# Shared expert of a mixture-of-experts layer: its 704 columns cut as five blocks of 128 and a rest of 64, in place of four of 128 and two of 96

## What was changed

The 704 columns become five blocks of 128 and a rest of 64. The host lays the weights of gate and up out so that the rest's 64 gate columns and 64 up columns lie side by side: one product of 128 output rows gives both, gate in partitions 0 to 63 of a bank and up in 64 to 127. Silu writes its result to partitions 64 to 127 of `hid`, the multiplication writes to 0 to 63. The high part of the hidden values goes to partitions 0 to 63 of one tile and the low part to 64 to 127 of the same tile; the host repeats the 64 rows of the down weights, so that one matmul over all 128 partitions gives high by high plus low by high, and a second over 64 partitions gives high by low. The third chunk of the down weights is now read with 128 rows per block too.

```diff
-SBLOCKS = [(0, 128), (128, 128), (256, 128), (384, 128), (512, 96), (608, 96)]
+SBLOCKS = 6
+SFULL = SI // P
+SREST = SI - SFULL * P
+HROWS = P // 2
...
             def hidden(g, b):
-                n, m = g * NB + b, SBLOCKS[b][1]
+                n, m = g * NB + b, P if b < LAST else HROWS
                 act.wait_ge(S["g_ps"], n + 1)
                 wait(act, S["a_lo"], n - 1)
-                nc.scalar.activation(hid[0:m, b % 2, :], gate_b[b % 2][0:m, :], ACT.Silu).then_inc(S["act"], 1)
+                nc.scalar.activation(hid[P - m:P, b % 2, :], gate_b[b % 2][0:m, :], ACT.Silu).then_inc(S["act"], 1)
...
             def hidden(g, b):
-                n, m = g * NB + b, SBLOCKS[b][1]
+                n = g * NB + b
                 dve.wait_ge(S["act"], n + 1)
-                dve.wait_ge(S["u_ps"], n + 1)
-                nc.vector.tensor_tensor(hid[0:m, b % 2, :], hid[0:m, b % 2, :], up_b[b % 2][0:m, :], ALU.mult).then_inc(S["hid"], 1)
+                if b < LAST:
+                    dve.wait_ge(S["u_ps"], g * LAST + b + 1)
+                    nc.vector.tensor_tensor(hid[:, b % 2, :], hid[:, b % 2, :], up_b[b % 2][:, :], ALU.mult).then_inc(S["hid"], 1)
+                else:
+                    nc.vector.tensor_tensor(hid[0:HROWS, b % 2, :], hid[HROWS:P, b % 2, :], gate_b[b % 2][HROWS:P, :], ALU.mult).then_inc(S["hid"], 1)
                 dve.wait_ge(S["a_hi"], n + 1)
                 wait(dve, S["fc2"], n - 2)
-                nc.vector.tensor_tensor(a1[1][0:m, b % RING, :], hid[0:m, b % 2, :], a1[0][0:m, b % RING, :].bitcast(F32), ALU.subtract).then_inc(S["a_lo"], 1)
+                if b < LAST:
+                    nc.vector.tensor_tensor(a1[1][:, b % RING, :], hid[:, b % 2, :], a1[0][:, b % RING, :].bitcast(F32), ALU.subtract).then_inc(S["a_lo"], 1)
+                else:
+                    nc.vector.tensor_tensor(a1[0][HROWS:P, b % RING, :], hid[0:HROWS, b % 2, :], a1[0][0:HROWS, b % RING, :].bitcast(F32),
+                                            ALU.subtract).then_inc(S["a_lo"], 1)
...
             def first_product(g, b):
                 n = g * NB + b
-                start, m = SBLOCKS[b]
                 cols = bass.ds(g * G, G)
-                for part, dst, done, free in ((0, gate_b, "g_ps", "act"), (SI, up_b, "u_ps", "hid")):
-                    wait(pe, S[free], n - 1)
+                for part, dst, done in ((0, gate_b, "g_ps"), (SFULL * P, up_b, "u_ps")):
+                    if b == LAST and done == "u_ps":
+                        continue
+                    start = part + b * P if b < LAST else 2 * SFULL * P
+
+                    wait(pe, S["act" if done == "g_ps" and b != 1 else "hid"], n - 1)
                     for k in range(KB):
                         for i, (wn, xn_) in enumerate(((0, 0), (0, 1), (1, 0))):
-                            mm = nc.tensor.matmul(dst[b % 2][0:m, :], wsg[wn][:, k, part + start:part + start + m], h3T[xn_][:, k, cols],
+                            mm = nc.tensor.matmul(dst[b % 2][:, :], wsg[wn][:, k, start:start + P], h3T[xn_][:, k, cols],
                                                   start=(k == 0 and i == 0), stop=(k == KB - 1 and i == 2))
                     mm.then_inc(S[done], 1)
...
-                    for j, (an, wn) in enumerate(((0, 0), (0, 1), (1, 0))):
+                    for an, wn, m in ((0, 0, P), (0, 1, P), (1, 0, P)) if b < LAST else ((0, 0, P), (0, 1, HROWS)):
                         mm = nc.tensor.matmul(dst, a1[an][0:m, b % RING, i * P:i * P + P], wsd[wn][0:m, b, :],
-                                              start=(b == 0 and j == 0 and i % 2 == 0), stop=(b == NB - 1 and j == 2), skip_group_check=True)
+                                              start=(b == 0 and an + wn == 0 and i % 2 == 0), stop=(b == LAST and wn == 1), skip_group_check=True)
...
+    arrays["shared_gu"] = flat(np.concatenate([gu[:, 0:full], gu[:, SI:SI + full], gu[:, full:SI], gu[:, SI + full:]], axis=1))
+    arrays["shared_d"] = flat(np.concatenate([down, down[full:SI]]))
```

More of the change, by code:

```diff
@@ L1163, in shared_and_dispatch @@
     INT = mybir.dt.int32
-    NB = len(SBLOCKS)
+    NB, LAST = SBLOCKS, SBLOCKS - 1
     RING, SKEW = 3, 2
@@ L1208, in chunk @@
             b = 2 * n
-            start, m = SBLOCKS[b]
-            return (io["shared_d"][start:start + 2 * m, :].rearrange("(b p) n -> p b n", p=m),
-                    stage[0:m, n % 2, :, 0:E], [w[0:m, b:b + 2, :] for w in wsd])
+            return (io["shared_d"][b * P:(b + 2) * P, :].rearrange("(b p) n -> p b n", p=P),
+                    stage[:, n % 2, :, 0:E], [w[:, b:b + 2, :] for w in wsd])
         def arrived(n, p):
@@ L1819 @@
     arrays["expert_d"] = flat(np.transpose(inputs["L0_ffn_expert_down"], (2, 0, 1)))
-    arrays["shared_gu"] = flat(np.transpose(inputs["L0_ffn_shared_gate_up"]))
-    arrays["shared_d"] = flat(np.transpose(inputs["L0_ffn_shared_down"]))
+    gu, down = np.transpose(inputs["L0_ffn_shared_gate_up"]), np.transpose(inputs["L0_ffn_shared_down"])
+    full = SFULL * P
+    arrays["shared_gu"] = flat(np.concatenate([gu[:, 0:full], gu[:, SI:SI + full], gu[:, full:SI], gu[:, SI + full:]], axis=1))
+    arrays["shared_d"] = flat(np.concatenate([down, down[full:SI]]))
     arrays.update(shape_tables())
```

## The program it belongs to

```python
def _silu_mul(gu, inter):
    return jax.nn.silu(gu[:, :inter]) * gu[:, inter:]
...
shared = _silu_mul(x @ shared_gate_up.T, SI) @ shared_down.T
shared = shared * jax.nn.sigmoid(x @ shared_gate_vec.T)
...
return (shared + sparse).reshape(orig_shape)
```

## Where the time went without the edit

| | |
|---|---|
| time, median of 3 | 786.66 us |
| the profiled execution, its own time | 784.19 us |
| its span in the trace | 782.4 us |
| mean granted TensorE clock, share of full | 0.863 |
| TensorE matmuls, busy | 571.4 us (73%), 4194 instructions |
| VectorE busy | 490.6 us (63%) |
| ScalarE busy | 285.6 us (36%) |
| GpSimd busy | 342.5 us (44%) |
| gate and up matmuls (L1506), 3 sets of 96 | 42.0 + 41.1 + 41.1 us busy |
| indirect DMAs of the dispatch (L1291), 64 | 63.1 us busy |

### Profiler output for the unedited kernel

One profiled execution on the slowest core, in us unless ns is written; L12 is line 12 of the kernel. 1 busy time (PEld: TensorE's weight loads), 2 busy tenths in 40 slices (PEclk: granted clock), 3 DMA queues, 4 the chain that ended last, 5 costly groups with the idle time before them and its releaser, 6 DMA issues. The chain is left out here.

```text
span 782.4 us, 14866 instructions
## 1 busy us (share of the span) xinstructions
PE 571.4 (73%) x4194; PEld 489.9 (63%) x4195; DVE 490.6 (63%) x1190; ACT 285.6 (36%) x692; POOL 342.5 (44%) x424
## 2 busy tenths in 40 slices
PE   3367999999839988783883126999359999999900
PEld 1255777777628877672661114888249999999900
DVE  0568888889715475666650004876457777777758
ACT  2235455554416453341231001344144444444400
POOL 0134666667535366575177771000104444444410
PEclk9699999999959999995795555999759999999965
DMA  9112122220016652511172220443566444444168
GB/s 310 66 41 62 42 69 67 67 66 27 1 37 209 190 164 68 191 47 54 52 240 103 102 102 27 122 129 95 173 169 185 129 135 126 131 134 123 67 261 309
DMA packets 66122, 91.82 MB, mean 117 GB/s; under 512 B 8544, under 2 KB 56480, under 8 KB 66080
## 3 DMA queue, kind: packets, MB, share of 16 engines
q1 hardware_dynamic: 56144, 69.79, 29.5%
q0 software_dynamic: 6912, 19.01, 6.7%
q10 hardware_dynamic: 3024, 2.50, 1.0%
HBM read 53.23 MB, written 35.95 MB: 114 GB/s over the span
## 5 line engine op out<-in xcount | busy, mean ns | idle before, releaser
L1637 POOL DMA_INDIRECT results<-yb,xe x80 | 77.0, 962 | 109.2 <-DVE yb L1720 82.7
L1291 POOL DMA_INDIRECT dispatched<-rows,slot x64 | 63.1, 985 | 30.1 <-issue 16.3
L1431 DVE TENSOR_TENSOR hid<-hid,bank 128x512 f32<-128x512 f32 (+1 forms) x24 | 16.4, 682 | 79.1 <-remote 49.1
L1769 PE MATMUL bank<-wgu_hi,xT_hi 128*128 x160 | 60.3, 377 | 2.6 <-DVE xT_lo L1701 2.6
L1714 DVE TENSOR_TENSOR e_hT_lo<-bank,e_hT_hi 128x256 fp32r<-128x256 f32 x80 | 34.0, 425 | 32.7 <-issue 20.1
L980 DVE TENSOR_TENSOR a_lo<-act,a_hi 128x512 fp32r<-128x512 f32 x32 | 28.3, 886 | 39.5 <-ACT a_hi L946 39.1
L1769 PE MATMUL bank<-wgu_lo,xT_hi 128*128 x160 | 53.0, 331 | 0.0
L1769 PE MATMUL bank<-wgu_hi,xT_lo 128*128 x160 | 52.9, 331 | 0.0
L1506 PE MATMUL bank<-h3T_hi,wsg_hi 128*128 128x512 f32 (+1 forms) x96 | 42.0, 437 | 11.6 <-issue 10.2
L1506 PE MATMUL bank<-h3T_hi,wsg_lo 128*128 128x512 f32 (+1 forms) x96 | 41.1, 428 | 11.6 <-issue 11.6
L1506 PE MATMUL bank<-h3T_lo,wsg_hi 128*128 128x512 f32 (+1 forms) x96 | 41.1, 428 | 11.2 <-issue 11.2
(11 more groups left out here) (235 smaller groups left out, 1946.5 us busy)
## 6 DMA issues: line engine op xcount, KB each, us to landing
dispatched<-fill SPq DMA_DIRECT2D x20, 520.0 KB, 6.8
xe<-dispatched SPq DMA_DIRECT2D x80, 130.0 KB
trig<-t_trig SPq DMA_DIRECT2D x16, 512.0 KB
stage<-expert_gu SPq DMA_DIRECT2D x16, 352.0 KB
wgu_hi<-results SPq DMA_DIRECT2D x11, 512.0 KB
xt<-L_attn_x SPq DMA_DIRECT2D x32, 128.0 KB, 4.7
wgu_lo<-results SPq DMA_DIRECT2D x5, 512.0 KB, 17.0
x_rows<-h_all SPq DMA_DIRECT2D x16, 128.0 KB
```

The lines of the kernel that those rows point to most:

```text
L1291: pool.indirect_dma_start(out=dram["dispatched"], out_offset=bass.IndirectOffsetOnAxis(ap=slot[:, k, t:t + 1], axis=0), in_=rows[:, t, :], ...
L1637: pool.indirect_dma_start(out=dram["results"], out_offset=bass.IndirectOffsetOnAxis(ap=xe[:, r, E:E + 1].bitcast(INT), axis=0), in_=yb[:, ...
L1769: mm = nc.tensor.matmul(gu_bank[p][:, 0:GU], xT[xn_][:, p, k, :], wgu[wn][:, k, e, :], start=(k == 0 and i == 0), stop=(k == KB - 1 and i ...
```

## A guess before measuring

TensorE was taken to bound the shared stage after the starved stretch; four groups at 1.86 us give 7.4 us, and the sum 786.66 - 7.3 gave about 779.4 us, 8 times in 10 between 776.0 and 782.6.

## Timing with the edit

New time over old: 1.0061, so slower.

The changed kernel takes 789.79 us (median of 42 executions, 786.17 to 795.42) against 786.67 us of the kernel before, ratio 1.0061, 95% interval 1.0043 to 1.0080 (the quotient of the two medians alone is 1.0040). Timed once more with other executions of both it stood at 789.57 us against 787.81 us, 1.0016 (0.9993 to 1.0040). It was forecast at 779.4 us; it is not faster, and by the larger comparison it is slower by 0.6%.

A forecast was written before the change was run, and what follows sets the result against it.

The forecast's parts named there:

- Waits of TensorE on VectorE: Second half of the shared expert's stage: VectorE's busy share would rise from 66% to some 72%, still with slack.
- Two matmuls in place of three save 0.48 us in a group: Rest's down product: one matmul of 256 columns fewer for each of four token tiles, 4 x 0.12 us per group.
- TensorE is the bound from the starved stretch on: Shared stage after the starved stretch: TensorE limits to the end, 20.00 of 20 us busy at full clock, VectorE 13.12.
- the prediction's price for a group: Shared stage, each group of 512 tokens: TensorE loses 6 x 0.23 + 4 x 0.12 = 1.86 us of work.
- the rest's gate and up: Made one product, it takes 6 matmuls of 512 columns out of each group, at 0.23 us each.
- Group 0's share isn't lost, TensorE stands further on: Group 0's saving, before or within the starved stretch, still counts: TensorE is further on when that stretch ends.
- The end of the starved stretch: Shared stage, about 479 us: set by the dispatch's indirect DMAs, which the change leaves alone.
- its own two figures (7.4 and 6): Shared stage saving: 7.4 us over four groups, or 6 us if the starved stretch begins at a fixed instruction.
- The named way to the other side: Last block's down product waits for hidden values in each group, 10.4 us against 7.4 saved, about 790 us; slower: 0.03.

## Looking back

### Why the prediction was wrong

It said 779.4 us, 7.3 us less than before; the kernel takes 789.8 us. The main cause is the down product of the 64 columns left over (the rest): the prediction counted it as a saving, and it became a loss, 4.3 us apart over three groups. Waits of TensorE on VectorE, which the prediction ruled out, were almost as large, 4.2 us in the trace that is added up below.

The stage of the shared expert works on four groups of 512 tokens, numbered from 0. Up to about 104 us into the stage, in group 1, TensorE is starved while GpSimd issues the dispatch's indirect DMAs (7 or 8 matmuls in 20 us). Most of group 1 and all of groups 2 and 3 lie behind that stretch.

**"Two matmuls in place of three save 0.48 us in a group": sign wrong, and the main cause.** The prediction gave a matmul of 256 columns 0.12 us whatever its rows. Its evidence, blocks of 96 rows beside blocks of 128, was read rightly and carried too far. In the kernel before, the down product at 96 rows:

```profile
507.28 0.28 PE L1522 MATMUL bank<-wsd_hi,s_a_hi 96*128 96x256 f32 x1
507.40 0.28 PE L1522 MATMUL bank<-wsd_lo,s_a_hi 96*128 96x256 f32 x1
```

A 96-row matmul costs as one of 128 rows does, and so does one of 64 rows among its like, but not one of 64 rows between two of 128. In the changed kernel the two alternate and the starts are 0.31 us apart, because the weight load (0.18 to 0.19 us) is no longer hidden behind the matmul before it. The product takes 2.4 us for 8 matmuls where it took 1.43 us for 12: 0.96 us lost in a group, not 0.48 us won. Two runs show it from both sides. With the second matmul over all 128 rows, which multiplies more and issues the same number, the product took 0.95 us, the stage 183.45 us and the kernel 785.5 us, 0.9985 of before in place of 1.0061 (or of 1.0016, the changed kernel's second comparison). With such steps alone put into the kernel before, it took 1.0071 of its time (1.0049 to 1.0094). The Trainium skill, TensorEngine Tiling (Array Packing), says under Key Properties that a change of tiling mode drains TensorE, and lists under Available Configurations modes of 128, 64 and 32 rows. The traces fit that, with about 0.19 us for each step between 64 rows and 96 or 128, and none between 96 and 128; that the row count of a matmul sets the mode is an inference.

**"TensorE is the bound from the starved stretch on": right for groups 2 and 3, wrong for group 1.** The prediction took VectorE's share of 66% from 530 to 550 us, in group 3, and let it stand for all that lies behind the starved stretch. (That share, forecast to rise to 72%, was 59% in the changed kernel, 11.79 of 20 us.) In group 1 VectorE also numbers the experts' tiles and weighs the choices, its routing work. There its blocks are 5.0 us apart, and from 484 to 504 us it is busy for 17.04 of 20 us; three waits of 0.69 us for ScalarE's cast fill 2.1 us of the rest. TensorE needs 4.2 us for a block but had come out of the starved stretch behind, so in the kernel before the two just met. Taking TensorE's work away there buys a wait. Waits of TensorE in the changed kernel's second trace, from 480 to 558 us (total, times, longest):

```profile
PE bank L1518 <- DVE hid L1436: 2.1, 1, 2.1
PE bank L1518 <- DVE hid L1434: 0.4, 1, 0.4
```

and in its first, where TensorE had come out further ahead:

```profile
PE bank L1518 <- DVE hid L1436: 2.1, 1, 2.1
PE bank L1534 <- DVE s_a_lo L1440: 1.8, 1, 1.8
PE bank L1518 <- DVE hid L1434: 0.5, 1, 0.5
```

The first wait is seen in the timeline of the second trace:

```profile
505.10 0.69 DVE L1436 TENSOR_TENSOR hid<-hid,bank 64x512 f32<-64x512 f32 x1
...
505.84 0.76 PE L1518 MATMUL bank<-h3T_hi,wsg_hi 128*128 128x512 f32 x1 [2.14 <-DVE hid L1436]
506.35 0.59 ACT L1320 ACTIVATE hid<-bank 128x512 f32<-128x512 f32 x1
506.40 0.63 PE L1518 MATMUL bank<-h3T_lo,wsg_hi 128*128 128x512 f32 x1
```

and in the kernel before, at the same place:

```profile
503.97 0.28 PE L1522 MATMUL bank<-wsd_hi,s_a_lo 96*128 96x256 f32 x1
504.09 0.40 PE L1506 MATMUL bank<-h3T_hi,wsg_hi 128*128 128x512 f32 x1
...
505.04 0.68 DVE L1431 TENSOR_TENSOR hid<-hid,bank 96x512 f32<-96x512 f32 x1
```

VectorE's multiplication for group 1's last block starts 131.1 us into the stage in both. Before, TensorE was already in the next group's gate product by then, as that bank waited only for ScalarE's silu. In the changed kernel the rest's up half lies in the gate's bank too, so this gate product waits for VectorE; what this alone costs wasn't tried. After the wait the starts are 0.43 us apart for some eight matmuls in place of 0.23, at a mean granted clock of 0.69 over 504 to 509 us.

The kernel before shows the same bound where it gets ahead. In its second trace group 1's first down product began 110.2 us into the stage and not 111.9, TensorE then waited for VectorE in group 1, and the stage took 186.30 us all the same. With the inputs' new layout alone the figures were 109.6 us and 186.25 us. Waits in the second trace of the kernel before:

```profile
PE bank L1506 <- DVE hid L1431: 1.1, 2, 0.6
```

With the second matmul over all 128 rows and, on top of it, the routing work moved into the starved stretch, where VectorE has nothing to do, the waits were gone, the stage fell by another 5.6 us to 177.82 us and the kernel took 779.6 us, 0.9886 of before. From group 1's first down product to TensorE's last matmul of the stage it took 62.4 us where the kernel before took 67.8: 5.4 us less, close to the 3 x 1.86 us that the prediction's price for a group gives. So that price came true only with the row steps gone and VectorE's routing work moved; that this kernel's time lies near the forecast does not bear the prediction out. What the move would give in the kernel before, or beside 64-row matmuls, wasn't measured.

**The sum, from the end of the starved stretch to TensorE's last matmul of the stage** (second trace of the changed kernel against the first of the kernel before, both coming out of it in the down product of group 0's last block): the rest's gate and up, 3 x -1.38 = -4.1 us, as predicted; three products next to group 1's last block, longer by 0.7, 2.3 and 1.3 us, waits and lower clock, +4.2 us; the rest's down product, 3 x 0.96 = +2.9 us; remainder +0.4 us. Together +3.4 us, and the stages are 189.88 and 186.50 us long. Three groups were forecast at -5.6 us; of the 9.0 us between, the down product has 4.3 and the waits 4.2. In the changed kernel's first trace TensorE came out of the starved stretch a product further on, 5.2 us ahead of the second; 3.4 us of that were left after group 1's waits, and the stage took 186.47 us.

**"Group 0's share isn't lost, TensorE stands further on": not dependable.** Group 1's first down product began 106.8 us into the stage in one trace of the changed kernel and 112.0 us in the other, against 111.9 and 110.2 us in the kernel before. The end of the starved stretch was judged rightly. Taken as the first matmul with the next one less than 1 us behind it, it came 103.3 to 104.7 us into the stage in all nine traces, 6 to 8 us behind the issue of the last indirect DMA. The sum took 7.3 us, near the upper of its own two figures (7.4 and 6), without a reason; this is small beside the two misses.

**The named way to the other side** (an open chain of silu, product, cast and subtraction in every group, 790 us) hit the time and not the mechanism, by luck: the waits on VectorE stood in and next to group 1 alone.

Left open: the size. The two comparisons gave +0.6% and +0.2%, with intervals that don't meet (1.0043 to 1.0080, 0.9993 to 1.0040). The stages of two traces were 0 and 3.4 us longer, and the start of the stage scattered by 5 us between executions of either program: 377.8 to 379.0 us in the four traces with a granted clock of 0.67 to 0.77 from 45 to 60 us, 373.4 to 376.9 us in the five with 0.89. Both intervals exclude the forecast gain of 0.9%; how much slower the change is lies between these numbers.

### What to carry to other kernels

Give neighbouring matmuls the same row count even if some rows add a harmless term: here a step between 64 rows and 128 cost 0.19 us, more than the 0.12 us of a matmul of 256 columns. Read the slack of the second engine in each group that the change touches, by its distance from block to block with its waits, not from one full stretch later on. And where two results come to share a bank, look at which engine now frees it: the bank here had waited for ScalarE alone and came to wait for VectorE.

### What the hardware showed that was not expected

- 256-column matmuls start 0.12 us apart at 128 rows, at 96 rows, at 64 rows among their like. Where 128 and 64 rows alternate they start 0.31 us apart, and in the order 96, 64, 96 a set of three takes 0.75 us: about 0.19 us more for each step. The load of 64 rows itself takes no longer (0.18 against 0.19 us).
- During the dispatch's indirect DMAs not only TensorE is starved. In the changed kernel's first trace VectorE's first product of group 1 started at 461.56 us, though ScalarE had begun the silu that it needs at 443.99 us and TensorE's up product was done near 410 us. The profile names no releaser ("remote"). What starves the engines there wasn't tried. VectorE work that was moved to 416 to 432 us, the start of that stretch, ran with hardly a gap up to 425 us and with gaps of 0.5 to 1.6 us behind it.
